# Experts of a mixture-of-experts block: first product in three rounded passes, second product transposed and turned back

### What does this kernel compute?

```python
h = layernorm(x) * (1 + ca) + sa
x = x + ga * attention(h)                 # 16 heads, 8 x 256 tokens, C = 128
h = layernorm(x) * (1 + cb) + sb
# _L0_ffn_ref(h): 8 experts, 2 of them per token, cap = 320 slots each, F = 512
xe = h[tok]                                                   # (8, 320, 128)
h1 = gelu(einsum('ech,ehf->ecf', xe, W1) + b1[:, None, :])
y = einsum('ecf,efh->ech', h1, W2) + b2[:, None, :]
out = zeros.at[tok].add(y * gate[..., None]) + h
x = x + gb * layernorm(out, gamma, beta)
```

### What does the change do?

W1 and the gathered, transposed rows are each split into a high part (rounded to float32r by ScalarE) and a low part (what remains, by VectorE); the first product becomes three float32r passes: high by high, high by low, low by high (`mm3`, which the attention already uses). W1 is loaded into the space of `y_got`, and split from there. The second product is made transposed (W2 stationary, 320 slots as columns); ScalarE evicts it and adds b2, now one value per partition; TensorE turns it back in tiles of 128 slots (`expert_out`), the shared middle tile with the odd expert; VectorE then combines it with gate and residual. The two steps for an expert's rows come one iteration later than before. The end writes into `hn` in place of `out_sb`.

```diff
-        w1_sb = sb("w1_sb", [P, E, F])
+        w1_r = sb("w1_r", [P, 2, E, F], f32r)
         w2_sb = sb("w2_sb", [P, E, FT, C])
         y_got = sb("y_got", [P, NT, 2, C])
+        w1_raw = y_got[:, :, :, :].rearrange("p t k n -> p (t k n)").rearrange("p (e f) -> p e f", e=E)
...
-        xeT = sb("xeT", [P, E // 2, 2 * CAP])
+        xeT = sb("xeT", [P, 2, E // 2, 2 * CAP], f32r)
+        yT = sb("yT", [P, 2, 2 * CAP])
...
-        out_sb = sb("out_sb", [P, NT, C])
-        b2_bc = sb("b2_bc", [P, E, C])
+        b2_sb = sb("b2_sb", [P, E])
...
-        y_base = sb("y_base", [P, 2, 3, C])
+        y_base = sb("y_base", [P, 2, PAIR, C])
...
-            nc.vector.tensor_tensor(out_sb[:, lo:hi, :], hn[:, lo:hi, :], xr[:, lo:hi, :], op=ALU.add
+            nc.vector.tensor_tensor(hn[:, lo:hi, :], hn[:, lo:hi, :], xr[:, lo:hi, :], op=ALU.add
                                     ).then_inc(out_made, 1)
...
+        def tiles_in(e):
+            return range(PAIR // 2 + 1) if e % 2 == 0 else range(PAIR // 2 + 1, PAIR)
+        def tiles_out(e):
+            return range(PAIR // 2) if e % 2 == 0 else range(PAIR // 2, PAIR)
+        def rows_of(e):
+            return PAIR * (e // 2) + (PAIR // 2) * (e % 2)
+        def slots_of(e):
+            return slice(CAP * (e % 2), CAP * (e % 2 + 1))
...
-            sp.dma_start(w1_sb[:, :, :], W1.rearrange("e c f -> c e f")).then_inc(ld_w1, 16)
+            sp.dma_start(w1_raw, W1.rearrange("e c f -> c e f")).then_inc(ld_w1, 16)
             sp.dma_start(w2_sb[:, :, :, :], W2.rearrange("e (f p) c -> p e f c", p=P)).then_inc(ld_w2, 16)
-            sp.dma_start(b2_bc[:, :, :], b2.partition_broadcast(P)).then_inc(ld_b2, 16)
+            sp.dma_start(b2_sb[:, :], b2.rearrange("e p -> p e"), allow_slow_non_contiguous=True).then_inc(ld_b2, 16)
...
-                    pool.wait_ge(y_copied, 6 * q + (1, 2, 4, 5, 6)[t])
+                    pool.wait_ge(y_copied, PAIR * q + t + 1)
...
+            act.wait_ge(ld_w1, 16)
             for e in range(E):
+                nc.scalar.activation(w1_r[:, HI, e, :], w1_raw[:, e, :], ACT.Copy).then_inc(w1_high, 1)
+            def x_part(e):
+                act.wait_ge(x_ready, e + 1)
+                here = tiles_in(e)
+                nc.scalar.activation(xeT[:, HI, e // 2, here[0] * P:(here[-1] + 1) * P],
+                                     banks[:, e % 2, 0:len(here) * P], ACT.Copy).then_inc(x_high, 1)
+            def y_part(e):
+                act.wait_ge(y_ready, e + 1)
+                if e >= 4 and e % 2 == 0:
+                    act.wait_ge(rows_ready, e - 2)
+                nc.scalar.activation(yT[:, e // 2 % 2, slots_of(e)], banks[:, 6, 0:CAP], ACT.Identity,
+                                     bias=b2_sb[:, e:e + 1]).then_inc(yT_copied, 1)
+            act.wait_ge(ld_b2, 16)
+            x_part(0)
+            for e in range(E + 2):
+                if e >= 2:
+                    y_part(e - 2)
+                if e >= E:
+                    continue
                 for f in range(FT):
                     act.wait_ge(f_ready, FT * e + f + 1)
                     if e >= 2:
                         act.wait_ge(y_ready, e - 1)
                     nc.scalar.activation(gT[:, e % 2, f, :], banks[:, 2 + f, 0:CAP], ACT.Gelu,
                                          bias=b1_sb[:, e, f:f + 1]).then_inc(gelu_done, 1)
+                if e + 1 < E:
+                    x_part(e + 1)
...
-                pe.wait_ge(ld_w1, 16)
+                pe.wait_ge(w1_low, e + 1)
                 for f in range(FT):
                     if e >= 1:
                         pe.wait_ge(gelu_done, FT * (e - 1) + f + 1)
-                    mm(banks[:, 2 + f, 0:CAP], w1_sb[:, e, f * P:(f + 1) * P],
-                       xeT[:, e // 2, CAP * (e % 2):CAP * (e % 2 + 1)],
-                       start=True, stop=True).then_inc(f_ready, 1)
+                    mm3(banks[:, 2 + f, 0:CAP], lambda a: w1_r[:, a, e, f * P:(f + 1) * P],
+                        lambda a: xeT[:, a, e // 2, slots_of(e)], True, True).then_inc(f_ready, 1)
 
             def second(e):
-                pe.wait_ge(gelu_done, FT * (e + 1))
                 pe.wait_ge(ld_w2, 16)
+                if e >= 1:
+                    pe.wait_ge(yT_copied, e)
+                for f in range(FT):
+                    pe.wait_ge(gelu_done, FT * e + f + 1)
+                    last = mm(banks[:, 6, 0:CAP], w2_sb[:, e, f, :], gT[:, e % 2, f, :],
+                              start=f == 0, stop=f == FT - 1)
+                last.then_inc(y_ready, 1)
+            def expert_out(e):
+                pe.wait_ge(yT_copied, e + 1)
+                if e >= 1:
+                    pe.wait_ge(y_copied, rows_of(e))
+                for k, t in enumerate(tiles_out(e)):
+                    last = tr(banks[:, 7, k * C:(k + 1) * C], yT[:, e // 2 % 2, t * P:(t + 1) * P], ident[:, :])
+                last.then_inc(rows_ready, 1)
+            expert_in(0)
+            for e in range(E):
+                first(e)
                 if e >= 2:
-                    pe.wait_ge(y_copied, 3 * (e - 2) + 3)
-                for k, (tile, first_row, end_row) in enumerate(y_tiles(e)):
-                    lo = tile * P + first_row - CAP * (e % 2)
-                    for f in range(FT):
-                        last = mm(banks[first_row:end_row, 6 + e % 2, k * C:(k + 1) * C],
-                                  gT[:, e % 2, f, lo:lo + end_row - first_row], w2_sb[:, e, f, :],
-                                  start=f == 0, stop=f == FT - 1)
-                last.then_inc(y_ready, 1)
-            expert_in(0)
-            for e in range(E + 1):
-                if e < E:
-                    first(e)
+                    expert_out(e - 2)
                 if e + 1 < E:
                     expert_in(e + 1)
                 if e >= 1:
                     second(e - 1)
+            second(E - 1)
+            expert_out(E - 2)
+            expert_out(E - 1)
...
-            def tiles_of(e):
-                return (0, PAIR // 2 + 1) if e % 2 == 0 else (PAIR // 2 + 1, PAIR)
+            for e in range(E):
+                dve.wait_ge(w1_high, e + 1)
+                v.tensor_tensor(w1_r[:, LO, e, :], w1_raw[:, e, :], w1_r[:, HI, e, :].bitcast(f32),
+                                op=ALU.subtract).then_inc(w1_low, 1)
 
             def rows_in(e):
-                lo, hi = tiles_of(e)
-                dve.wait_ge(x_ready, e + 1)
-                v.tensor_copy(xeT[:, e // 2, lo * P:hi * P], banks[:, e % 2, 0:(hi - lo) * P]).then_inc(x_copied, 1)
+                dve.wait_ge(x_high, e + 1)
+                here = tiles_in(e)
+                part = slice(here[0] * P, (here[-1] + 1) * P)
+                v.tensor_tensor(xeT[:, LO, e // 2, part], banks[:, e % 2, 0:len(here) * P],
+                                xeT[:, HI, e // 2, part].bitcast(f32), op=ALU.subtract).then_inc(x_copied, 1)
 
             def y_bases(e):
 
-                lo, hi = tiles_of(e)
-                here = slice(PAIR * (e // 2) + lo, PAIR * (e // 2) + hi)
-                link(v.tensor_tensor(gate_two[:, here, :], xe_sb[:, e // 2, lo:hi, C:], rank_is[:, here, :],
-                                     op=ALU.mult))
-                v.tensor_tensor(gate_of[:, here], gate_two[:, here, 0], gate_two[:, here, 1], op=ALU.add
+                q, here = e // 2, tiles_in(e)
+                lo, hi = here[0], here[-1] + 1
+                at_ = slice(PAIR * q + lo, PAIR * q + hi)
+                link(v.tensor_tensor(gate_two[:, at_, :], xe_sb[:, q, lo:hi, C:], rank_is[:, at_, :], op=ALU.mult))
+                v.tensor_tensor(gate_of[:, at_], gate_two[:, at_, 0], gate_two[:, at_, 1], op=ALU.add
                                 ).then_inc(slot_gates, 1)
+                if e >= 4 and e % 2 == 0:
+                    dve.wait_ge(y_copied, PAIR * (q - 1))
+                for t in here:
+                    last = v.tensor_scalar(y_base[:, q % 2, t, :], xe_sb[:, q, t, 0:C],
+                                           rank_is[:, PAIR * q + t, 0:1], None, op0=ALU.mult)
+                last.then_inc(base_made, 1)
+            def y_out(e):
+                q = e // 2
                 dve.wait_ge(slot_gates, e + 1)
-                if e == 0:
-                    dve.wait_ge(ld_b2, 16)
-                if e >= 2:
-                    dve.wait_ge(y_copied, 3 * (e - 1))
-                for k, (tile, first_row, end_row) in enumerate(y_tiles(e)):
-                    at_ = PAIR * (e // 2) + tile
-                    last = v.tensor_scalar(y_base[first_row:end_row, e % 2, k, :], b2_bc[first_row:end_row, e, :],
-                                           gate_of[first_row:end_row, at_:at_ + 1], None, op0=ALU.mult)
-                last.then_inc(b2_scaled, 1)
-                dve.wait_ge(b2_scaled, e + 1)
-                for k, (tile, first_row, end_row) in enumerate(y_tiles(e)):
-                    at_, base = PAIR * (e // 2) + tile, y_base[first_row:end_row, e % 2, k, :]
```

(69 more changed lines are left out.)

### What did one profiled run look like?

How to read it: one execution, slowest core, us unless ns; L and a number is a source line. 1 busy time by engine, 2 the same in 40 slices (tenths; PEclk the granted TensorE clock), 3 DMA queues, 4 the chain that set the end, 5 groups by cost and what they waited for, 6 DMA issues and landing times.

```text
span 458.6 us, 8285 instructions
## 1 busy us (share of the span) xinstructions
PE 373.8 (82%) x2653; PEld 323.1 (70%) x2653; DVE 355.7 (78%) x1370; ACT 267.0 (58%) x814; POOL 193.1 (42%) x211
## 2 busy tenths in 40 slices
PE   2678999999999999999999999988266467999300
PEld 0557889998998998998998998877164334888300
DVE  3767898899989989999989889976576673566176
ACT  1448798887887887877887886873010002443004
POOL 3028775833632642652553444442100017774500
PEclk9679999999999999999999999999759959999855
DMA  9894000000000000000000000000099006440053
GB/s 189 275 326 95 1 1 1 2 1 1 1 2 1 1 2 1 1 1 1 1 2 1 1 1 2 1 1 2 16 289 294 1 4 50 48 29 19 2 181 91
DMA packets 34298, 22.27 MB, mean 49 GB/s; under 512 B 15528, under 2 KB 31288, under 8 KB 34128
## 3 DMA queue, kind: packets, MB, share of 16 engines
q1 hardware_dynamic: 32016, 19.89, 16.1%
q0 software_dynamic: 1280, 1.67, 4.1%
q10 hardware_dynamic: 960, 0.20, 0.2%
HBM read 17.16 MB, written 5.57 MB: 50 GB/s over the span
## 4 chain that ended last, share of the span: by engine, by line
PE 47%; DVE 26%; ACT 15%; issue 5%; DMA 4%; SPq 1%; POOL 1%; POOLq 0%; ACTq 0%; DVEq 0%
PE banks L706 10%; PE banks L708 9%; PE banks L707 9%; ACT S L576 7%; PE banks L747 5%; PE banks L920 5%; ACT pT L589 4%; PE banks L908 4%; DVE kT L1079 4%; DVE pT L1079 3%; ACT u_r L601 3%; DVE S L1074 2%; DMA xr<-in_L_attn_x_dram 2%; PE banks L867 2%; DVE nw L959 2%
## 5 line engine op out<-in xcount | busy, mean ns | idle before, releaser
L484 POOL TENSOR_TENSOR S<-S,rowinv 128x512 f32<-128x512 f32 x64 | 93.8, 1468 | 131.9 <-DVE rowinv L1101 131.8
L576 ACT ACTIVATE S<-S,rowmin 128x128 f32<-128x128 f32 (+1 forms) x256 | 113.7, 448 | 39.2 <-DVE rowmin L1074 39.2
L1074 DVE CUSTOM_DVE_ANT_0 S<-banks,bias_sb 128x128 f32<-128x128 f32 (+1 forms) x256 | 75.9, 352 | 17.0 <-PE banks L708 16.9
L1079 DVE TENSOR_TENSOR pT<-banks,pT 128x512 fp32r<-128x512 f32 x96 | 65.6, 684 | 6.4 <-ACT pT L589 5.0
L747 PE MATMUL banks<-ident,S 128*128 128x128 f32 x384 | 57.6, 272 | 2.3 <-DVE pT L1079 1.6
L589 ACT ACTIVATE pT<-banks 128x512 fp32r<-128x512 f32 x96 | 56.2, 585 | 3.5 <-PE banks L747 3.5
L647 ACT ACTIVATE gT<-banks,b_sb 128x320 f32<-128x320 f32 x32 | 16.9, 527 | 68.3 <-PE banks L908 68.0
L576 ACT ACTIVATION_READ_ACCUMULATOR S<-S,rowmin 128x1 f32 x256 | 49.1, 192 | 0.0
L706 PE MATMUL banks<-pT,h_r 128*128 128x512 f32 (+1 forms) x128 | 43.9, 343 | 4.9 <-DVE pT L1079 2.8
L747 PEld LDWEIGHTS banks<-ident,S 128*128 128x128 f32 x384 | 44.2, 139 | 3.6 <-DVE pT L1079 2.3
L1079 DVE TENSOR_TENSOR kT<-banks,kT 128x512 fp32r<-128x512 f32 x64 | 42.8, 684 | 4.1 <-ACT kT L617 3.9
(11 more groups left out here) (218 smaller groups left out, 874.8 us busy)
## 6 DMA issues: line engine op xcount, KB each, us to landing
mod<-mod_dram SPq DMA_DIRECT2D x1, 2304.0 KB, 10.5
bias_sb<-band_dram SPq DMA_DIRECT2D x1, 2048.0 KB, 10.4
w_sb<-in_L_ffn_W_dram SPq DMA_DIRECT2D x1, 2048.0 KB, 13.5
y_got<-ye_dram SPq DMA_DIRECT2D x4, 512.0 KB, 5.5
ye_dram<-zeros SPq DMA_DIRECT2D x1, 1024.0 KB, 13.7
h_dram<-hn SPq DMA_DIRECT2D x1, 1024.0 KB, 7.2
ye_dram<-hn SPq DMA_DIRECT2D x1, 1024.0 KB, 9.4
out_dram<-out_sb SPq DMA_DIRECT2D x4, 256.0 KB, 2.3
```

Source lines behind the costliest of these rows:

```text
L484: t_(part, part, rowinv[:, r, HG * k:HG * k + HG].unsqueeze(2) .to_broadcast([P, HG, hi - lo]), op=ALU.mult).then_inc(normed, 1)
L576: nc.scalar.activation(part, part, ACT.Exp, scale=-1.0, bias=rowmin[:, r, k:k + 1], accum_out=rowsum[:, r, k:k + 1]).then_inc(expd, 1)
L1074: v.tensor_tensor_reduce(out=dst, in0=src, in1=row, scale=-1.0, scalar=3e38, op0=ALU.add, op1=ALU.min, accum_out=rowmin[:, r, col:col + 1] ...
L1079: return v.tensor_tensor(dst, src, high.bitcast(f32), op=ALU.subtract)
```

### How long did it take before?

| | us |
|---|---|
| median of three executions (460.23 to 460.69) | 460.67 |
| the profiled execution, its own time | 460.33 |
| its span in the profile | 458.6 |
| TensorE's transposes of expert 0 begin | 383.73 |
| first product of expert 2 begins | 393.72 |
| first product of expert 7 begins | 420.90 |
| VectorE starts on the rows of expert 6 | 426.06 |
| results read back from memory, issued | 434.47 |

### Faster or slower?

The edit hardly moved the run time (-0.38%).

| | before | after |
|---|---|---|
| median of 20 executions each, us | 460.72 | 459.78 |
| profiled execution, its own time, us | 460.33 | 458.22 |
| its span, us | 458.6 | 456.5 |

The ratio is 0.9962 (0.9946 to 0.9977): by it 0.4% faster, 1.7 us, while the two medians lie 0.94 us apart. In a later set, with 12 executions of the changed kernel beside 23 of before, it was 0.9935 (0.9913 to 0.9958), 3.0 us.

What follows compares the result with a forecast made beforehand. TensorE was taken to set the pace: five iterations gain 3.5 us, the ends give most back, expert 6's rows leave 0.9 us sooner and GpSimd's five scatters set the end. Likeliest 459.8 us, range 457.8 to 461.4.

Steps and rivals of the forecast that it cites:

- 459.8 us, faster, from a gain per expert that the ends mostly give back: Whole kernel: likeliest 459.8 us; five iterations gain 3.5 us, expert 6's rows leave 0.9 us sooner; faster had chance 0.45.
- An expert costs 0.7 us less: TensorE in the expert loop: an expert takes near 4.7 us in place of about 5.4 us.
- Two thirds of it from the first product: TensorE, per expert: first product from 2.4 to 1.75 us; second from 3.0 to 2.4 us, plus about 0.3 us turning back.
- The start gives its share back, and expert 2's first product begins where it did: Start of expert stage: copy, then subtraction replace a 0.56 us eviction, expert 1's copy queues behind Gelu; expert 2's start unchanged.
- The end gives back 2.6 us, since expert 6's rows wait behind expert 7's second product: After expert 7's first product begins: expert 6's rows leave 7.8 us later, where it was 5.2 us.
- The other side: Start: idle stretches lower TensorE's clock, or Gelu's late table load delays copies and first products; 462 us, slower given 0.21.

### Why was the prediction right, and where its sizes were off?

The main cause is that TensorE needs less time for an expert: it is busy without a gap from expert 2's first product to expert 7's in both kernels, and its iteration fell from 5.44 to 4.44 us. Of that, 0.60 us come from the transposed second product and 0.40 from the three passes: with the second product alone an iteration took 4.83 us, with the first product alone 5.03. Five iterations brought 5.0 us, the start 0.8 us more, and the end gave back 2.9 us. From the known slots to the read-back that left 2.86 us, and the kernel took 0.9962 of its time before (0.9946 to 0.9977). How the two halves share these 2.86 us is another matter: with the second product alone the end took 3.08 us more and the stage only 0.85 us less than before, and the three passes on top of it brought the other 2.01 us.

- *459.8 us, faster, from a gain per expert that the ends mostly give back.* Measured: 459.78 us. The signs of the middle and of the end, TensorE as the engine that sets an expert's pace, and the cause were right. That the number itself was hit is luck: the forecast had 0.9 us saved in this stage, the profile shows 2.86, and 0.76 us were lost ahead of the stage, which was not foreseen. By the ratio the gain is 1.7 us and not 0.9.
- *An expert costs 0.7 us less.* Too small: 0.99 us. The forecast mixed two measures. Its 5.4 us for before is a step from start to start, but its 4.7 us for after (1.75 for the passes, 2.4 for the second product, 0.3 for turning back, and the transposes) takes the second product at its busy time. That runs on past the start of the next group: eight float32 instructions of 320 columns have 2.32 us busy, and the next operation starts after 2.16. With 2.16 in place of 2.4 the same sum comes to 4.46 us, and 4.44 were measured.
- *Two thirds of it from the first product.* The other way round. The forecast took 2.4 us of busy time for the float32 product and 1.75 us from start to start for the passes, 0.65 us apart, and left 0.3 for the second product. From start to start, a float32 product of 320 columns takes 0.54 us (two instructions 0.27 us apart) and three float32r passes 0.44 us, four times an expert: 0.40 us. The Trainium skill, "FP8 and Floating Point Precision", section TensorE Precision Notes, counts four passes through the array for true float32; by that an estimate for three of four would be 0.75 of the time, and the measured 0.44 to 0.54 us is 0.81. In the second product the step to the next operation fell from 2.90 us before to 2.16 with the second product alone changed, and turning back costs 0.22 to 0.33 us of that. Twelve products of 128 columns became four of 320. The middle tile is no longer computed in two halves of 64 rows, which were no cheaper than whole tiles (from start to start of their weight loads before the change, eight instructions for 64 rows took 1.02 us, sixteen for 128 rows 1.78), so 1536 columns become 1280, and 24 instructions become 8 longer ones. By these numbers an estimate: at 2.90 us for 1536 columns the 256 fewer are worth 0.48 us, and the other 0.26 us would come from the longer instructions; no run separates the two.
- *The start gives its share back, and expert 2's first product begins where it did.* At 393.65 against 393.72 us, but the slots were known 0.76 us later, so the start gained 0.83 us. The new copy and subtraction and the queue behind Gelu cost 0.56 us up to expert 1's first product, which the forecast had taken to use up the gain of this stretch; the shorter first and second products of that iteration, 4.10 against 5.49 us, were worth more.
- *The end gives back 2.6 us, since expert 6's rows wait behind expert 7's second product.* Right, but only a part of the reason: from expert 7's first product to VectorE's first work on expert 6's rows it took 8.05 us after and 5.16 before, 2.9 us more. With the turning back of expert 6 moved ahead of that product, VectorE began on these rows 5.84 us after expert 7's first product, 2.2 us sooner, but the stage to the read-back became only 1.33 us shorter. GpSimd's 40 indirect DMAs then took 52.84 of the stage's 56.16 us without a wait between them, so GpSimd and no longer TensorE set the end. The kernel took 0.9918 of before (0.9884 to 0.9951), an interval that overlaps the changed kernel's.
- *The other side: a lower clock at the start, or a late table load.* The table load came late but cost nothing that can be seen. The lower clock did come, in one of two profiles of the changed kernel and in that with the first product alone (in the former 0.57 and then 0.50 of full speed, the 1.2 GHz level, for expert 0's first product). It cost 1.4 us in the former, whose stage still took less than before, 58.83 against 60.35 us.
- *Not foreseen: a later start of the stage.* In the profile of after the slots were known 0.76 us later than before, 0.54 of it in the routing. In the stretch from 350 to 358 us, where the tokens are counted, the granted clock was 0.58, against 1.00 before. Every profile with the new load of b2 had a clock of 0.58 to 0.85 there, and the kernel with the first product alone, which keeps the old load, had 1.00. Whether that load has to do with it was not tried and stays open. With 0.22 us from ahead of the routing it makes 2.86 us in the stage into 2.1 us in the profiled span.

The gain of the three passes in the time itself is less sure than in the trace: beside the same runs of before, the whole change had a median of 458.74 and the second product alone of 460.15 us, but the intervals of the ratios (0.9913 to 0.9958 and 0.9946 to 0.9983) overlap. In the profiles of that set the stage differed by 0.76 us and not by 2.01, as expert 0's first product ran at the lower clock with the whole change.

### What carries over to other kernels?

Where TensorE has no gap, compare starts with starts: the busy time of one matmul group overlaps the next, and mixing the two measures hid nearly a third of the gain. Before splitting a product into cheaper passes, look at its columns: fewer columns in longer instructions, in another orientation, gave more per iteration than the passes did (0.60 against 0.40 us). When a pipeline gets a further stage, write out the order of its last two steps by hand; one line there was worth 1.3 us of the stage. And see how much the next engine in line still waits before making the first one faster: GpSimd's waits beyond its usual 0.3 us between DMAs added up to 5.1 us before, 1.4 after the change and none with that line moved.

### What did the runs show of the hardware?

- The granted clock at the start of the expert stage differs between executions of one kernel: after an idle stretch of 1.23 us TensorE went on at 1.00 in one profile of the changed kernel and fell to 0.57, then 0.50, in the other. Nothing in these rows tells which it will be.
- VectorE's subtractions with both inputs in SBUF, eight in a row, lengthen the second and third indirect gather's issue on GpSimd from 1.00 to 1.28 and 1.50 us, and spreading the subtractions brings both back to 1.00. The Trainium skill, "SBUF — State Buffer", section "Who interferes with whom", says that such an instruction contends with a GpSimd instruction that reads SBUF, and that the order of issue decides which of the two waits. The gather reads its row numbers from SBUF, and the trace agrees in direction; the added 0.3 to 0.5 us are less than the 0.61 us in which the subtractions follow each other. The same section of the Trainium skill infers that `tensor_tensor`, the form of these subtractions, does not hold up the generation of a DMA's descriptors; here the issues did become longer, and the measurement decides.
- The issues of the 40 indirect DMAs are a limit of their own. Each keeps GpSimd for about 1.0 us and the next begins 0.3 us later, so that 40 of them took 52.84 us without a wait in the kernel with expert 6's turning back moved ahead.
